# Attention scores as four 32-row matmul tiles in three accumulated passes, with score and product steps in strict turn

## The chip, the core and the metric

The kernel runs on one core of a Trainium2 chip. The metric is the time of one execution on the device, in microseconds. Five engines work side by side, each through its own list of instructions, and meet at semaphores: TensorE multiplies matrices, VectorE and ScalarE work on elements, GpSimd does memsets, index work and indirect transfers, and SyncE (SP) issues DMA transfers. TensorE reads from the on-chip memory SBUF (128 partitions) and writes to PSUM (128 partitions, 8 banks of 512 fp32 columns).

## The reference, cut to what matters

One layer on x of 1 x 256 x 64 x 64, so 256 channels and 4096 tokens: attention over tokens with 8 heads of 32 channels, then a mixture of 8 experts with 2 chosen per token.

```python
x = x + conv(_ln_c(x), w_qkv, w_proj, temperature)
t = tokens(x);  t = t + ffn(_ln_t(t), ...)          # top 2 of 8 experts, gelu

# conv:
q, k, v = split(einsum('oc,bcs->bos', w_qkv, xf))   # 8 heads, d = 32, 4096 tokens
q, k = l2norm(q), l2norm(k)
attn = softmax(einsum('bhsd,bhtd->bhst', q, k) * temperature)
out  = einsum('bhst,bhtd->bhsd', attn, v)
out  = einsum('oc,bchw->bohw', w_proj, out)
```

Everything is fp32. The change concerns the attention, that is 8 heads x 4096 queries x 4096 keys with a contraction over only 32 channels.

## The kernel before, in words

The program has three stages. `qkv_phase` computes q, k and v for 8 blocks of 512 tokens, `back_phase` holds the attention (function `attention`) and then the output projection, the norm and the routing, and `expert_phase` runs the experts over 37 tiles of 256 tokens.

**Split numbers.** TensorE takes q and k as fp32r. To keep accuracy, each is split into a high part and a low part, and a score is high x high + high x low + low x high. `qkv_phase` stores the parts to DRAM (`qk_parts`) and, for head 0, straight into the SBUF tiles `k_rows` and `q_rows` (L180 to L189, on SP). Before the change the three terms lie below each other in the 128 partitions: `k_rows` holds [high, high, low, ones] and `q_rows` [high, low, high, shift], 32 rows each. One matmul over 128 rows so gives the whole score, and a row of shift values x ones subtracts what keeps the exponential in range (L170 to L176, L394 to L401; for large temperatures only). Both tiles have two buffers, and the next head is loaded in one go (L544 to L559).

**Steps and units.** The attention walks over 16 sub-blocks: 8 heads x 2 sets of 2048 queries. A sub-block has 32 steps, one for each tile of 128 keys. A step has four query blocks of 512 and is cut into two units (halves) of two blocks. For each unit:

1. TensorE computes scores (L571): 2 matmuls, keys stationary (128 x 128), 512 queries moving, into two PSUM banks. There are three such score buffers (NS = 3), so a unit waits until the exponential of three units before is done (L568).
2. ScalarE computes exp from PSUM into `probs` in SBUF (L663), 1024 columns at once. There are six step buffers of `probs` (NP = 6), so ScalarE may run six steps ahead of those that read them.
3. TensorE computes products (L583) for a whole step: 4 matmuls, one for each query block, values stationary (128 keys x 32 channels). They are column tiles of the array (`tile_position=(0, j * D)`): four of them stand side by side and write 32 partitions each of one bank. They are plain fp32, and the trace shows each as two instructions.
4. VectorE adds the step's probabilities into a running sum (L698), 2048 columns, for the denominators. The 32 steps of a sub-block are summed in groups (GROUPS = [11, 11, 10]). A group's first add takes two tiles of `probs`, so a group of n steps costs n - 1 adds; each later add waits for the one before it (L696). At the end of a group TensorE sums over the partitions (L603, `denominators`, four column tiles), at the step that DEN_AFTER names.

Once in a sub-block ScalarE copies the finished products and denominators out of PSUM (L651, L655), TensorE transposes both (L611, L618), and VectorE inverts (L675) and normalises (L680).

**Order.** The order on TensorE is written out by hand (L623 to L643): three score units, one step of products, three score units, two steps of products. SP waits for scores of a whole head before it loads the head after the next (L557 to L559); then it loads what the later stages need (L879 to L896), into a part of SBUF whose layout `late_tensors` gives: it reuses the place of `k_rows`, `q_rows` and `v_tokens`.

Of the kernel before, what the change touches and what calls it, by code (L numbers as in the profile page):

```python
# [17 lines left out]
E = 8  # L18
# [12 lines left out]

LN_C_EPS = 1e-6
# [21 lines left out]
def qkv_phase(nc, x, w_qkv_t, temperature, qk_dram, shift_dram, v_sb, k_rows, q_rows):  # L54
# [18 lines left out]
    ROW_PARTS = [(HIGH, LOW, HIGH), (HIGH, HIGH, LOW)]  # L73
    STORES = 2 * CC + 2 * len(ROW_PARTS[0])
    with ExitStack() as ctx:
# [6 lines left out]
        temp_col = sb("temp_col", [HEADS, 1], F32)  # L82
        temp_neg = sb("temp_neg", [HEADS, 1], F32)
        temp_abs = sb("temp_abs", [HEADS, 1], F32)
        shift_col = sb("shift_col", [HEADS, 1], F32)
        shift_zero = sb("shift_zero", [HEADS, TB], F32)
        shift_rows = sb("shift_rows", [HEADS, TB], F32R)
# [26 lines left out]
        rows_set = sem("rows_set")  # L114
        shift_step = sem("shift_step")
        shift_stored = sem("shift_stored")
        shift_loaded = sem("shift_loaded")
# [43 lines left out]
        def _(sp):  # L161
# [5 lines left out]
            sp.dma_start(temp_col[:], temperature).then_inc(temp_loaded, DMA)  # L167
            sp.dma_start(temp_row[:, 0:HEADS], temperature.rearrange("h a -> a h").to_broadcast([P, HEADS])
                         ).then_inc(temp_loaded, DMA)
            sp.wait_ge(shift_step, 4)  # L170
            sp.wait_ge(rows_set, 2)
            for n in range(NB):
                sp.dma_start(shift_dram[:, n * TB:(n + 1) * TB].bitcast(F32), shift_rows[:].bitcast(F32)
                             ).then_inc(shift_stored, DMA)
                sp.dma_start(q_rows[3 * D:3 * D + 1, 0, n * TB:(n + 1) * TB].bitcast(F32),
                             shift_rows[0:1].bitcast(F32)).then_inc(shift_loaded, DMA)  # L176

            def store(i, u):
                tokens = bass.ds((2 * i + u) * TB, TB)
                for kind, rows in enumerate((q_rows, k_rows)):  # L180

                    sp.wait_ge(low_ready, START + 2 * Q * (2 * i + u) + 2 * (Q - 1) + kind + 1)
# [8 lines left out]
            with sp.Fori(0, NB // 2 - 1) as i:  # L191
                for u in range(2):
                    sp.wait_ge(cen_ready, 2 * i + u + 1)
                    sp.dma_start(x_blk[:, u], x_blocks[:, :, bass.ds((2 * i + u + 2) * TB, TB)]
                                 ).then_inc(x_loaded[u], DMA)
                    store(i, u)
            for u in range(2):
                store(NB // 2 - 1, u)
            for buffer_stored in stored:
                sp.wait_ge(buffer_stored, START + DMA * STORES * NB // 2)  # L200
            sp.wait_ge(shift_stored, DMA * NB)
            sp.wait_ge(shift_loaded, DMA * NB)

        @block.gpsimd
        def _(pool):
# [4 lines left out]

            pool.wait_ge(ident_set, 2)
# [78 lines left out]
        def _(act):  # L290
# [16 lines left out]
            def high(n, i, u, q):  # L307
                for kind in range(2):
                    act.wait_ge(turned, START + 2 * n + kind + 1)
                    act.wait_ge(stored[u], START + DMA * STORES * i)  # L310
# [56 lines left out]
        def _(dve):  # L367
# [5 lines left out]
            nc.vector.memset(shift_zero[:], 0.0)  # L373
# [8 lines left out]
            def x_low(i, u):  # L382
# [10 lines left out]
            dve.wait_ge(temp_loaded, DMA * 2)  # L393
            nc.vector.tensor_scalar(temp_neg[:], temp_col[:], -1.0, None, ALU.mult).then_inc(shift_step, 1)  # L394
            dve.wait_ge(shift_step, 1)
            nc.vector.tensor_tensor(temp_abs[:], temp_col[:], temp_neg[:], ALU.max).then_inc(shift_step, 1)
            dve.wait_ge(shift_step, 2)
            nc.vector.tensor_scalar(shift_col[:], temp_abs[:], EXP_SAFE, -1.0, ALU.max, ALU.mult).then_inc(shift_step, 1)
            dve.wait_ge(shift_step, 3)
            nc.vector.tensor_scalar(shift_rows[:], shift_zero[:], shift_col[:], EXP_SAFE, ALU.add, ALU.add  # L400
                                    ).then_inc(shift_step, 1)  # L401
# [85 lines left out]
QB = 4  # L487
SB = HW // (QB * TB)
# [3 lines left out]
def attention(nc, sem, psum, ident, ones, qk_dram, shift_dram, v_sb, k_rows, q_rows, probs, group_sum, out_raw,  # L492
# [7 lines left out]
    GROUPS = [11, 11, 10]  # L500
# [4 lines left out]
    DEN_AFTER = [14, 25, 2]  # L505
# [20 lines left out]
    even_loaded = sem("even_loaded")  # L526
    odd_loaded = sem("odd_loaded")
# [12 lines left out]
    head_loaded = [even_loaded, odd_loaded]  # L540
    LOADS = 6 * DMA

    def sync(sp):
        def load(h):  # L544
            u = h % 2
            for rows, part in ((0, 0), (D, 0), (2 * D, 1)):
# [14 lines left out]
    def tensor(pe):  # L561
# [61 lines left out]
        for n in range(NSB):  # L623
            unit, step = UNITS * n, KT * n
            for _ in range(KT // 3):
# [3 lines left out]
                if step > 0:  # L629
                    products(step - 1)  # L630
# [948 lines left out]
```

## Time and profile before

| | us |
|---|---|
| median of 3 runs (lowest, highest) | 1825.18 (1824.41, 1825.73) |
| the profiled execution | 1824.68 |
| its span | 1822.9 |
| busy in the span: PE (TensorE) | 1745.0 (96%) |
| DVE (VectorE) | 1477.4 (81%) |
| ACT (ScalarE) | 1331.7 (73%) |
| POOL (GpSimd) | 237.7 (13%) |
| L663, exponentials, 1024 of them | 967.8 |
| L698, adds to a sum, 416 of them | 953.5 |
| L571, score matmuls, 2048 of them | 594.8 |
| L583, product matmuls, 4096 of them | 513.1 |

Busy is the time in which at least one instruction of the engine (or of the line) was under way. Matmuls are pipelined, so several of them overlap, and a busy TensorE needn't be at its peak. PEld is TensorE's loading of stationary operands, and PEclk the granted share of TensorE's clock of 2.4 GHz, 0.975 over the whole span. The profile is of one execution; shares are averages over stages that have different limits, and the attention (139.75 to about 1255 us) is by far the longest of them.

### The profile page before, as it was taken

How to read it: one execution, taken by the hardware profiler on the slowest of the kernel's cores; microseconds unless marked ns; L12 is line 12 of the kernel's file. 1: busy time of each engine (PE TensorE's matmuls, PEld its weight loads, DVE VectorE, ACT ScalarE, POOL GpSimd, SP SyncE). 2: the span in 40 equal slices, each digit the busy share in tenths (PEclk: the TensorE clock that was granted, in tenths of full speed). 3: DMA queues.
4: the chain of work that ended last, by engine and by line, in shares of the span. 5: the costliest groups of instructions: out<-in, count | busy, mean ns of one | idle time of the engine just before them, and what ended most of it. 6: DMA issues, size and time to landing. Idle time of an engine off the chain costs nothing. (4 is left out here: it accounts for less than half of the span.)

```text
span 1822.9 us, 30487 instructions
## 1 busy us (share of the span) xinstructions
PE 1745.0 (96%) x11420; PEld 1076.1 (59%) x11421; DVE 1477.4 (81%) x1419; ACT 1331.7 (73%) x1756; POOL 237.7 (13%) x242
## 2 busy tenths in 40 slices
PE   8979999999999999999999999999749999999997
PEld 6864444444444444444444444445749999999997
DVE  6867999999999999999999999998775555455543
ACT  4548888889889888888888888884206665655543
POOL 3000000000000000000000000000004544455544
PEclk9989999999999999999999999999859999999998
DMA  3663003003002002002002002004314433344223
GB/s 111 210 223 75 3 1 67 4 1 68 3 1 65 6 1 65 6 1 62 10 1 62 9 1 82 1 1 151 126 27 114 93 64 76 79 92 92 44 44 41
DMA packets 59742, 99.56 MB, mean 55 GB/s; under 512 B 11061, under 2 KB 41525, under 8 KB 58165
## 3 DMA queue, kind: packets, MB, share of 16 engines
q1 hardware_dynamic: 45244, 78.21, 14.7%
q0 software_dynamic: 14400, 20.01, 6.7%
q8 instruction: 65, 1.06, 0.3%
q14 instruction: 33, 0.27, 0.1%
HBM read 59.75 MB, written 35.29 MB: 52 GB/s over the span
## 5 line engine op out<-in xcount | busy, mean ns | idle before, releaser
L663 ACT ACTIVATE probs<-psum 128x1024 f32<-128x1024 f32 x1024 | 967.8, 1036 | 129.7 <-PE psum L571 122.4
L698 DVE TENSOR_TENSOR group_sum<-group_sum,probs 128x2048 f32<-128x2048 f32 x416 | 953.5, 2292 | 41.9 <-ACT probs L663 1.9
L571 PE MATMUL psum<-q_rows,k_rows 128*128 128x512 f32 x2048 | 594.8, 418 | 11.0 <-POOL ident L919 10.9
L571 PEld LDWEIGHTS psum<-q_rows,k_rows 128*128 128x128 f32 x2048 | 350.7, 188 | 372.4 <-ACT probs L663 303.2
L583 PE MATMUL psum<-probs,v_tokens 128*32 128x512 f32 x4096 | 513.1, 601 | 0.0
L1439 ACT ACTIVATE h_raw<-ps_h,b_cur 128x256 f32<-128x256 f32 x296 | 122.3, 464 | 158.8 <-PE ps_h L1390 156.5
L583 PEld LDWEIGHTS psum<-probs,v_tokens 128*32 128x32 f32 x4096 | 98.8, 109 | 222.9 <-issue 169.3
L1489 DVE TENSOR_TENSOR h_parts<-h_raw,h_parts 128x512 fp32r<-128x512 f32 x148 | 102.4, 693 | 133.9 <-ACT h_parts L1444 133.9
L1344 POOL DMA_INDIRECT out<-y,s_cols x74 | 120.2, 1625 | 62.1 <-DVE y L1504 39.6
L922 POOL MEMSET dump_zero<- 128x512 f32 x1 | 0.5, 533 | 970.3 <-PE psum L571 970.3
L1390 PE MATMUL ps_h<-xt_parts,w_first 128*128 128x256 f32 x960 | 120.6, 285 | 1.9 <-DVE xt_parts L1476 1.5
L1390 PEld LDWEIGHTS ps_h<-xt_parts,w_first 128*128 128x128 f32 x960 | 118.3, 191 | 2.7 <-issue 2.7
L1402 PE MATMUL ps_y<-w_first,h_parts 128*128 128x256 f32 x960 | 118.3, 282 | 0.0
L1402 PEld LDWEIGHTS ps_y<-w_first,h_parts 128*128 128x128 f32 x960 | 114.6, 188 | 0.0
L698 DVE TENSOR_TENSOR group_sum<-probs 128x2048 f32<-128x2048 f32 x48 | 109.7, 2285 | 5.6 <-ACT probs L663 5.6
L1402 PE MATMUL ps_y<-w_parts,h_parts 128*128 128x256 f32 x816 | 100.7, 282 | 0.0
L1390 PE MATMUL ps_h<-xt_parts,w_parts 128*128 128x256 f32 x816 | 100.7, 282 | 0.0
L1444 ACT ACTIVATE h_parts<-h_raw 128x512 fp32r<-128x512 f32 x148 | 93.6, 632 | 7.6
L1390 PEld LDWEIGHTS ps_h<-xt_parts,w_parts 128*128 128x128 f32 x816 | 99.1, 188 | 0.0
L1402 PEld LDWEIGHTS ps_y<-w_parts,h_parts 128*128 128x128 f32 x816 | 97.6, 189 | 0.0
L1500 DVE TENSOR_TENSOR y_bias<-ps_y,b_all 128x512 f32<-128x512 f32 x37 | 25.5, 690 | 82.0 <-PE ps_y L1402 82.0
L1322 POOL DMA_INDIRECT x_slots<-tok,g_cols x74 | 75.8, 1024 | 42.3 <-POOL g_cols L1330 30.7
(170 smaller groups left out, 1043.2 us busy)
## 6 DMA issues: line engine op xcount, KB each, us to landing
qk_parts<-parts SPq DMA_DIRECT2D x32, 512.0 KB, 3.4
w_raw<-W SPq DMA_DIRECT2D x16, 1024.0 KB, 5.7
k_rows<-qk_parts SPq DMA_DIRECT2D x21, 512.0 KB
q_rows<-qk_parts SPq DMA_DIRECT2D x7, 1024.0 KB
x_blk<-x SPq DMA_DIRECT2D x8, 512.0 KB, 3.7
x_blk<-x_rows SPq DMA_DIRECT2D x8, 512.0 KB, 5.2
out<-x_res SPq DMA_DIRECT2D x8, 512.0 KB, 3.3
tok<-x_tok SPq DMA_DIRECT2D x8, 512.0 KB, 3.6
```

The costliest lines, as they stand in the source:

```text
L571: mm = nc.tensor.matmul(ps_s[:, unit % NS, j * TB:(j + 1) * TB], k_rows[:, h % 2, kt * P:(kt + 1) * P], q_rows[:, h % 2, q0:q0 + TB], star ...
L583: mm = nc.tensor.matmul(ps_o[j * D:(j + 1) * D, :], v_sb[:, kt, h * D:(h + 1) * D], probs[:, m % NP, j * TB:(j + 1) * TB], start=kt == 0, ...
L663: nc.scalar.activation(probs[:, m % NP, half * HQ:(half + 1) * HQ], ps_s[:, unit % NS], ACT.Exp).then_inc(exp_done, 1)
L698: nc.vector.tensor_tensor(group_sum[:, (NG * n + g) % 2], first, probs[:, m % NP], ALU.add).then_inc(add_done, 1)
L1322: nc.gpsimd.indirect_dma_start(out=x_slots[:, c], out_offset=None, in_=tok_dram[:, :], in_offset=bass.IndirectOffsetOnAxis(ap=columns[:, c ...
L1344: nc.gpsimd.indirect_dma_start(out=acc_dram[:, :], out_offset=bass.IndirectOffsetOnAxis(ap=s_cols[:, c:c + 1], axis=0), in_=y[:, c], in_of ...
L1390: mm = nc.tensor.matmul(ps_h[:, jb, k], w1[u][:, a, c, j * P:(j + 1) * P], xt[:, b, c], start=n == 0, stop=n == CC * len(TERMS) - 1)
L1402: mm = nc.tensor.matmul(ps_y[:, s], h[:, a, j, s * P:(s + 1) * P], w2[u][:, b, j], start=j == 0 and n == 0 and s == 0, stop=j == HJ - 1 an ...
L1439: last = nc.scalar.activation(h_raw[:, jb % 2, k], ps_h[:, jb, k], ACT.Gelu, bias=b1_cur[:, u, j:j + 1])
L1444: nc.scalar.activation(h[:, HIGH, jb * PAIR:(jb + 1) * PAIR], h_raw[:, jb % 2], ACT.Copy).then_inc(h_high, 1)
L1489: nc.vector.tensor_tensor(h[:, LOW, jb * PAIR:(jb + 1) * PAIR], h_raw[:, jb % 2], h[:, HIGH, jb * PAIR:(jb + 1) * PAIR].bitcast(F32), ALU. ...
L1500: nc.vector.tensor_tensor(y_bias[:], ps_y[:], b2_all[:, bass.ds(e, 1)].to_broadcast([P, CH, C]), ALU.add).then_inc(bias_added, 1)
```

## The change

Scores are no longer one matmul over 128 rows. The four query blocks of a step each get a strip of 32 rows of the array (`tile_position=(j * D, 0)`), with the keys' high and low parts stored in all four strips, and the three terms become three passes that accumulate in PSUM. Twelve matmuls of 32 rows a step stand in the place of four of 128. Unit by unit order goes: a step's scores wait once, for the exponential that frees its second buffer, and TensorE takes the scores of step m and the products of step m - 1 in turn. The shift becomes the exponential's bias, so the rows of ones, their memsets on GpSimd and the shift's stores go. The groups are now four of eight steps. Keys have one buffer and are reloaded in four quarters as they come free; queries keep two. The first stage stores head 0 in the new form. The layout behind changes with the smaller tiles, and the two bias tables of the experts are now loaded after the last product.

```diff
@@ first stage, SP @@
-            sp.dma_start(temp_col[:], temperature).then_inc(temp_loaded, DMA)
...
-            sp.wait_ge(shift_step, 4)
-            sp.wait_ge(rows_set, 2)
-            for n in range(NB):
-                sp.dma_start(shift_dram[:, n * TB:(n + 1) * TB].bitcast(F32), shift_rows[:].bitcast(F32)
...
-                    for r, part in enumerate(ROW_PARTS[kind]):
-                        sp.dma_start(rows[r * D:(r + 1) * D, 0, tokens].bitcast(F32),
-                                     parts[0:D, u, kind, 0, part].bitcast(F32)).then_inc(stored[u], DMA)
+                    if kind == 0:
+                        j = b % QB
+                        sp.dma_start(q_rows[j * D:(j + 1) * D, 0, :, b // QB].bitcast(F32),
+                                     parts[0:D, u, kind, 0].bitcast(F32)).then_inc(stored[u], DMA)
+                    else:
+                        for j in range(QB):
+                            sp.dma_start(k_rows[j * D:(j + 1) * D, :, tokens].bitcast(F32),
+                                         parts[0:D, u, kind, 0].bitcast(F32)).then_inc(stored[u], DMA)
@@ first stage, GpSimd @@
-            nc.gpsimd.memset(q_rows[3 * D:, :].bitcast(F32), 0.0).then_inc(rows_set, 1)
-            pool.wait_ge(rows_set, 1)
-            nc.gpsimd.memset(k_rows[3 * D:, :].bitcast(F32), 1.0).then_inc(rows_set, 1)
@@ attention @@
-    GROUPS = [11, 11, 10]
+    GROUPS = [8, 8, 8, 8]
-    DEN_AFTER = [14, 25, 2]
+    DEN_AFTER = [12, 19, 27, 2]
+    CHUNKS = 4
+    KC = KT // CHUNKS
+    TERMS = [(0, 0), (0, 1), (1, 0)]
...
+        def load_k(h, c):
+            keys = slice(c * KC * P, (c + 1) * KC * P)
+            for j in range(QB):
+                sp.dma_start(k_rows[j * D:(j + 1) * D, :, keys].bitcast(F32),
+                             qk_dram[1, :, h * D:(h + 1) * D, keys].bitcast(F32).rearrange("a d t -> d a t")
+                             ).then_inc(k_loaded[c], DMA)
+
+        load_q(1)
+        for h in range(1, HEADS):
+            for c in range(CHUNKS):
+                sp.wait_ge(s_ready, HALVES * (STEPS * h - KT + KC * (c + 1)))
+                load_k(h, c)
+            if h + 1 < HEADS:
+                load_q(h + 1)
@@ attention, TensorE @@
-            if unit >= NS:
-                pe.wait_ge(exp_done, unit - NS + 1)
-            for j in range(HQ // TB):
-                q0 = (s * QB + half * (HQ // TB) + j) * TB
-                mm = nc.tensor.matmul(ps_s[:, unit % NS, j * TB:(j + 1) * TB],
-                                      k_rows[:, h % 2, kt * P:(kt + 1) * P], q_rows[:, h % 2, q0:q0 + TB],
-                                      start=True, stop=True)
-            mm.then_inc(s_ready, 1)
+            if h > 0 and m % STEPS == 0:
+                pe.wait_ge(q_loaded[h % 2], 2 * QB * DMA * ((h + 1) // 2))
+            if h > 0 and s == 0 and kt % KC == 0:
+                pe.wait_ge(k_loaded[kt // KC], QB * DMA * h)
+            if HALVES * m + 1 >= NS:
+                pe.wait_ge(exp_done, HALVES * m + 1 - NS + 1)
+            for n, (a, b) in enumerate(TERMS):
+                for j in range(QB):
+                    unit = HALVES * m + j // (QB // HALVES)
+                    at = j % (QB // HALVES) * TB
+                    rows = slice(j * D, (j + 1) * D)
+                    mm = nc.tensor.matmul(ps_s[:, unit % NS, at:at + TB], k_rows[rows, a, kt * P:(kt + 1) * P],
+                                          q_rows[rows, h % 2, b, s], start=n == 0, stop=n == len(TERMS) - 1,
+                                          tile_position=(j * D, 0))
+                    if n == len(TERMS) - 1 and j % 2 == 1:
+                        mm.then_inc(s_ready, 1)
...
-        for n in range(NSB):
-            unit, step = UNITS * n, KT * n
-            for _ in range(KT // 3):
-                scores(unit)
-                scores(unit + 1)
-                scores(unit + 2)
...
+        scores(0)
+        for m in range(1, KT * NSB):
+            scores(m)
+            products(m - 1)
         products(KT * NSB - 1)
@@ attention, ScalarE @@
             nc.scalar.activation(probs[:, m % NP, half * HQ:(half + 1) * HQ], ps_s[:, unit % NS],
-                                 ACT.Exp).then_inc(exp_done, 1)
+                                 ACT.Exp, bias=shift[:, m // STEPS:m // STEPS + 1]).then_inc(exp_done, 1)
@@ back_phase, SP @@
-            sp.dma_start(b1_all[:], b1.rearrange("e p j -> p e j")).then_inc(biases_loaded, DMA)
-            sp.dma_start(b2_all[:], b2.rearrange("(a e) c -> a e c", a=1).to_broadcast([P, E, C])
-                         ).then_inc(biases_loaded, DMA)
...
             sp.dma_start(w2_raw[:], W2[0].rearrange("(j p) o -> p j o", p=P)).then_inc(weights_loaded, DMA)
+            sp.dma_start(b1_all[:], b1.rearrange("e p j -> p e j")).then_inc(biases_loaded, DMA)
+            sp.dma_start(b2_all[:], b2.rearrange("(a e) c -> a e c", a=1).to_broadcast([P, E, C])
+                         ).then_inc(biases_loaded, DMA)
```

## Rows read from the trace of the kernel before

**Rows 1.** Windows: stretch, span, busy us (instructions) by engine, PEclk, DMA share, GB/s.

```profile
277.00:287.00 10.00, 10.00 (x63) 4.30 (x66) 9.69 (x5) 9.65 (x12) 0.00 (x0) 1.00 0.97 206
...
200.00:1000.00 800.00, 800.00 (x4800) 341.53 (x4796) 769.88 (x359) 708.08 (x763) 0.00 (x0) 1.00 0.11 24
1400.00:1823.00 423.00, 407.14 (x3420) 406.03 (x3418) 204.73 (x390) 236.99 (x501) 203.98 (x209) 0.99 0.35 69
```

**Rows 2.** Timeline of DVE: start, us, engine, line, instruction, count, [idle before, releaser].

```profile
513.45 0.68 DVE L680 TENSOR_TENSOR out_all<-psum,rden 128x512 f32<-128x512 f32 x1
...
518.64 21.46 DVE L698 TENSOR_TENSOR group_sum<-group_sum,probs 128x2048 f32<-128x2048 f32 x9
540.02 2.29 DVE L698 TENSOR_TENSOR group_sum<-probs 128x2048 f32<-128x2048 f32 x1
...
1238.65 16.67 DVE L698 TENSOR_TENSOR group_sum<-group_sum,probs 128x2048 f32<-128x2048 f32 x7
```

**Rows 3.** Timeline of PE in narrow windows, the same columns, merged within each window.

```profile
139.75 4.87 PE L571 MATMUL psum<-q_rows,k_rows 128*128 128x512 f32 x12 [10.95 <-POOL ident L919]
...
494.02 1.07 PE L583 MATMUL psum<-probs,v_tokens 128*32 128x512 f32 x8
...
495.87 0.50 PE L571 MATMUL psum<-q_rows,k_rows 128*128 128x512 f32 x1
...
497.14 0.39 PE L571 MATMUL psum<-q_rows,k_rows 128*128 128x512 f32 x1
...
499.31 1.67 PE L571 MATMUL psum<-q_rows,k_rows 128*128 128x512 f32 x6
500.91 1.07 PE L583 MATMUL psum<-probs,v_tokens 128*32 128x512 f32 x8
...
502.32 1.64 PE L571 MATMUL psum<-q_rows,k_rows 128*128 128x512 f32 x6
503.89 1.93 PE L583 MATMUL psum<-probs,v_tokens 128*32 128x512 f32 x16
...
1245.30 0.73 PE L571 MATMUL psum<-q_rows,k_rows 128*128 128x512 f32 x2
...
1246.42 1.06 PE L583 MATMUL psum<-probs,v_tokens 128*32 128x512 f32 x8
1247.42 1.19 PE L571 MATMUL psum<-q_rows,k_rows 128*128 128x512 f32 x4
```

**Rows 4.** Timeline of ACT, the same columns.

```profile
487.00 2.86 ACT L663 ACTIVATE probs<-psum 128x1024 f32<-128x1024 f32 x3 [0.18 <-DVE group_sum L698]
...
490.21 2.89 ACT L663 ACTIVATE probs<-psum 128x1024 f32<-128x1024 f32 x3
...
1246.15 1.95 ACT L663 ACTIVATE probs<-psum 128x1024 f32<-128x1024 f32 x2 [0.67 <-PE psum L571]
1248.27 1.94 ACT L663 ACTIVATE probs<-psum 128x1024 f32<-128x1024 f32 x2 [0.17 <-PE psum L571]
```

**Rows 5.** Timeline of PEld, the same columns.

```profile
502.29 0.30 PEld L571 LDWEIGHTS psum<-q_rows,k_rows 128*128 128x128 f32 x2
...
503.89 0.16 PEld L583 LDWEIGHTS psum<-probs,v_tokens 128*32 128x32 f32 x8 [0.37 <-issue]
...
1250.26 0.14 PEld L583 LDWEIGHTS psum<-probs,v_tokens 128*32 128x32 f32 x4 [0.72 <-ACT probs L663]
```

**Rows 6.** Groups by line, 200 to 1000 us: count | busy us, mean ns | idle before.

```profile
L663 ACT ACTIVATE probs<-psum 128x1024 f32<-128x1024 f32 x739 | 699.0, 1036 | 91.9 <-PE psum L571 85.1 <-DVE group_sum L698 5.9
```

**Rows 7.** Timeline of SP, end of the first stage.

```profile
130.27 2.81 SPq L188 DMA_DIRECT2D q_rows<-parts  x3
```

**Rows 8.** Timeline of SP, around the end of the attention.

```profile
1115.30 2.75 SPq L890 DMA_DIRECT2D b_all<-b  x1
...
1256.48 0.38 SPq L899 DMA_DIRECT2D out<-x_res  x1
```

More of the change, by code:

```diff
@@ L166, in _, with store @@
             sp.dma_start(x_blk[:, 1], x_blocks[:, :, TB:2 * TB]).then_inc(x_loaded[1], DMA)
-            sp.dma_start(temp_col[:], temperature).then_inc(temp_loaded, DMA)
             sp.dma_start(temp_row[:, 0:HEADS], temperature.rearrange("h a -> a h").to_broadcast([P, HEADS])
                          ).then_inc(temp_loaded, DMA)
-            sp.wait_ge(shift_step, 4)
-            sp.wait_ge(rows_set, 2)
-            for n in range(NB):
-                sp.dma_start(shift_dram[:, n * TB:(n + 1) * TB].bitcast(F32), shift_rows[:].bitcast(F32)
[L174 to L182, printed above, removed]
+            def store(b, u):
+                tokens = slice(b * TB, (b + 1) * TB)
+                for kind in range(2):
+                    sp.wait_ge(low_ready, START + 2 * Q * b + 2 * (Q - 1) + kind + 1)
                     for c in range(CC):
@@ L309, in high @@
                     act.wait_ge(turned, START + 2 * n + kind + 1)
-                    act.wait_ge(stored[u], START + DMA * STORES * i)
+                    act.wait_ge(stored[u], START + DMA * (STORES) * i)
                     nc.scalar.activation(parts[:, u, kind, :, HIGH, q * ST:(q + 1) * ST], ps_turn[:, kind],
@@ L485, with attention @@
 ROW = C + TOP_K
-QB = 4
-SB = HW // (QB * TB)
 TS = TB // P
-def attention(nc, sem, psum, ident, ones, qk_dram, shift_dram, v_sb, k_rows, q_rows, probs, group_sum, out_raw,
+def attention(nc, sem, psum, ident, ones, qk_dram, shift, v_sb, k_rows, q_rows, probs, group_sum, out_raw,
               den_raw, rden, out_all, marks):
@@ L525, in attention @@
     ps_den = psum[:, 7]
-    even_loaded = sem("even_loaded")
-    odd_loaded = sem("odd_loaded")
+    k_loaded = [sem(f"k{c}_loaded") for c in range(CHUNKS)]
+    q_loaded = [sem(f"q{s}_loaded") for s in range(2)]
     s_ready = sem("s_ready")
@@ L561, in tensor, with scores @@
     def tensor(pe):
-        def scores(unit):
-            m, half = unit // HALVES, unit % HALVES
+        def scores(m):
             h, s, kt = m // STEPS, m // KT % SB, m % KT
-            if h > 0 and m % STEPS == 0 and half == 0:
-                pe.wait_ge(head_loaded[h % 2], LOADS * ((h + 1) // 2))
-            if unit >= NS:
-                pe.wait_ge(exp_done, unit - NS + 1)
-            for j in range(HQ // TB):
-                q0 = (s * QB + half * (HQ // TB) + j) * TB
-                mm = nc.tensor.matmul(ps_s[:, unit % NS, j * TB:(j + 1) * TB],
-                                      k_rows[:, h % 2, kt * P:(kt + 1) * P], q_rows[:, h % 2, q0:q0 + TB],
-                                      start=True, stop=True)
-            mm.then_inc(s_ready, 1)
+            if h > 0 and m % STEPS == 0:
[5 more added lines that the diff above has]
+            for n, (a, b) in enumerate(TERMS):
+                for j in range(QB):
+                    unit = HALVES * m + j // (QB // HALVES)
[6 more added lines that the diff above has]
+                        mm.then_inc(s_ready, 1)
@@ L590, in products @@
                 denominators(n, 1)
-            if kt == DEN_AFTER[2] and n > 0:
-                denominators(n - 1, 2)
+            if kt == DEN_AFTER[2]:
+                denominators(n, 2)
+            if kt == DEN_AFTER[3] and n > 0:
+                denominators(n - 1, 3)
             if kt == TURN_DEN_AFTER and n > 0:
@@ L1521, in program @@
     qk_dram = nc.dram_tensor("qk_parts", [2, 2, C, HW], F32R, kind="Internal").ap()
-    shift_dram = nc.dram_tensor("shift", [HEADS, HW], F32R, kind="Internal").ap()
     tok_dram = nc.dram_tensor("tok", [HW, ROW], F32, kind="Internal").ap()
@@ L1530, in program @@
         tile_bounds = sb("tile_bounds", [P, E + 1], I32)
+        shift = sb("shift", [P, HEADS], F32)
         with ExitStack() as early:
```

114 lines of the change are left out of this document (37 added, 77 removed).

## The prediction

> **What bounds the kernel now.** I read the busy time by stretch first, then VectorE's timeline, then TensorE's, then the moments at which one engine releases another.
>
> From 200 to 1000 us TensorE is busy all the time, VectorE 769.88 of 800 us and ScalarE 708.08 [rows 1]. Three engines are close together, so the busy shares don't name the bound. VectorE's timeline does [rows 2]. Nine adds of one group take 21.46 us and one takes 2.29, so they follow each other every (21.46 - 2.29) / 8 = 2.40 us. The next group's first add comes 2.21 us after the one before it (540.02 - 518.64 - 8 x 2.40), as it reads two probability tiles and no sum. A sub-block (32 steps) has three such first adds in 29: 26 x 2.40 + 3 x 2.21 + 0.4 (the norm at 513.45, in which one add comes later) = 69.4 us. The sub-blocks last just that: first score matmul at 139.75, last exponential over at 1248.27 + 1.94 = 1250.21 [rows 3, 4], so 1110.46 / 16 = 69.40. The attention is VectorE's chain of adds. TensorE comes close behind it, and ScalarE has room.
>
> **What changes on VectorE.** With GROUPS [8, 8, 8, 8] a sub-block has 28 adds, four of them first ones: 24 x 2.40 + 4 x 2.21 + 0.4 = 66.8 us. If VectorE stayed the bound, this would give 2.6 us in each of 16 sub-blocks, 42 us in all. So the question is whether the other two engines can follow at 66.8 / 32 = 2.09 us a step.
>
> **What changes on TensorE.** Per step (one key tile, four query blocks) go 4 score matmuls of 512 columns; 12 come, in three passes of four tiles. A pass of four tiles that run together costs what one matmul costs; the trace has no row-tiled matmul. The nearest row is the product matmuls, four column tiles together: 16 of them take 1.93 us, four waves of about 0.44, with their 8 weight loads issued in 0.16 us [rows 3, 5]. Bounds for a step's scores: three bare streams of 512 columns at 2.4 GHz, 0.64 us, and twelve in a row, 0.34 + 10 x 0.23 + 0.33 = 2.97 us. I take the value nearest the products, four at once.
>
> Then scores cost as three full-height matmuls do now. The first of a run lasts 0.34 to the second, since its weight load isn't hidden (0.73 for two, one is 0.39) [rows 3]; the next spacing is 0.23 (six in 1.67: (1.67 - 0.34 - 0.39) / 4); from the last to the first product 0.33 (500.91 - 499.31 - 0.34 - 4 x 0.23). Scores hold TensorE for 0.34 + 0.23 + 0.33 = 0.90 us. Products to the next scores take 1.00 (1246.42 to 1247.42), with denominators between 1.85 (494.02 to 495.87), with four transposes 1.41 (500.91 to 502.32) [rows 3]. TensorE alone would need 32 x 1.90 + 4 x 0.85 + 2 x 0.41 = 65.0 us a sub-block.
>
> The Trainium skill (TensorEngine Tiling (Array Packing), Key Properties) says that a change of tiling mode drains the array. The trace agrees in kind: 0.33 from a score to a product against 0.23 between scores [rows 3]. The change has two such switches in each step where before there were four in three steps; the 0.90 and the 1.00 hold them already.
>
> **The new chain, which I think decides.** Before, each score unit (half a step) waits for the exponential three units back. Now scores(m+1) as a whole waits until exponential 2m is over, as unit 2m+3 takes its buffer, and exponential 2m+2 can't start before the last pass of scores(m+1). So one exponential out of two and one scores step alternate, and nothing overlaps them:
> - exponential over to TensorE's weight load: 0.05 (1250.21 to 1250.26) [rows 4, 5];
> - first matmul to the end of the third pass's second tile, where unit 2m+2 is announced: 0.34 + 0.23 + 0.39, and 0.01 for the second tile behind the first, = 0.97;
> - its end to the exponential: 0.12 (1245.30 + 0.73 to 1246.15, where ScalarE waited for it) [rows 3, 4];
> - the exponential itself: 1.03 (mean 1036 ns) [rows 6].
>
> Together 2.17 us a step, more than VectorE's 2.09 and TensorE's 1.90. ScalarE's odd exponential (0.91 after the even one: 1.94 - 1.03) lies inside, and is over at 1.94; products(m) start right after it, at 0.91 from the start of scores(m+1), and end 0.26 before the next scores are due.
>
> Four steps of a sub-block have denominators behind the products: 0.91 + 1.85 = 2.76. Two have transposes: 0.91 + 1.41 = 2.32; the copy of denominators (some 0.47 of ScalarE, as the output's below) falls behind one of them and is covered. The output's copy splits a pair of exponentials, 1.38 apart instead of 0.91 (487.00 + 2.86 - 1.03 to 490.21) [rows 4]: products wait to 1.38, and the step lasts 2.38. The chain is closed, so each delay pushes all that follows; before, the buffers and VectorE's backlog took it up. A sub-block: 25 x 2.17 + 4 x 2.76 + 2 x 2.32 + 2.38 = 72.3 us against 69.4. Sixteen: +46.6 us.
>
> **The rest.** ScalarE's bias operand replaces a row of ones in the matmul, in the same instruction; at nothing. The loads grow from 3.1 to 5 MB a head, as keys are stored four times, and keys have one buffer: a quarter is reloaded when its last scores are done, 24 steps (over 50 us) before it is needed. A head's load now fills 0.97 of the DMA engines for 10 us [rows 1], so a quarter of 1 MB needs some 4: no wait. Without that cover it would cost those 4 us, 28 times.
>
> SP in the first stage: the shift's 16 small stores and the wait for two memsets go, but TensorE wasn't waiting for them. Behind the last block stand, besides the qk stores, three row stores for queries (2.81, 0.94 each) and three for keys [rows 7]; afterwards one row store for queries and four for keys, each of twice the data. At 0.94 each SP is done 0.9 us earlier; at double, 3.8 later. I take +1.2. At the end VectorE is now 5.1 us behind (its last add ends at 1238.65 + 16.67 = 1255.32, the exponentials at 1250.21) [rows 2, 4]; with room in each step it ends one add, 2.4, behind: -2.7. The bias loads move behind the wait for the last product. The longer holds SP for 2.75 us, and the first result store comes 6.3 us behind the last exponential today [rows 4, 8]; they fit between, or delay that store by some 3 us where VectorE is earlier, and nothing waits for it before two blocks on. At nothing.
>
> Sum: the profiled run took 1824.68 us (span 1822.9), the median is 0.50 more. 1824.68 + 46.6 + 1.2 - 2.7 = 1869.8, and 1870 against the median of 1825.18.
>
> **Rivals.**
> - *The chain is shorter and VectorE sets the end again.* It decides at 25c + 18.1 = 69.4, so at a step of c = 2.05, 0.12 less than mine. Between c = 2.05 and 1.95 the gain grows to 42 us: 1784. For it: of my 0.97 only 0.64 is streaming; 0.11 is the first weight load, the rest the matmul's tail, which a 32-row tile may not need in full. Against: the load's exposure and the tail are in every row that waited like this. The faster side lies here.
> - *Weight loads or issue in the way.* Full-height loads start 0.11 apart when nothing hides them (0.30 for two of 0.19) [rows 5]. If twelve go in turn, the tenth is there at 1.07; 1.07 + 0.39 + 1.20 (the chain's other links) = 2.66 a step. TensorE's scores would hold it 1.28 + 0.33 = 1.6, so 3.45 at denominators, 3.0 at transposes, and the copy's step 2.9: 66.5 + 13.8 + 6.0 + 2.9 = 89.2, +317 us, 2140. For issue, the densest long stretch shows 6838 instructions in 423 us, 0.062 each [rows 1]; 1360 in a sub-block would be 84.3, +239 us, 2063. Against both: column tiles issue 8 loads in 0.16 [rows 5]. The Trainium skill (TensorE: Matmul & The Clock Gate, LDWEIGHTS) holds that a load's time goes by its columns, so a 32-row one saves nothing; the same page (Part 3, The mechanism) lets loads of other row groups overlap, and no run here shows either for row tiles.
> - *The tiles don't run together*, so the change doesn't do what it says: 2.97 + 1.00 a step, 32 x 3.97 + 4.2 = 131.3, +990 us, 2815. The column tiles speak against it.
>
> **Chances.** My forecast 0.52, by itself 1835 to 1905 (c within 0.09). The shorter chain 0.28: 0.20 of it faster by over 0.2% (which is about what a measurement of this kernel can tell from no change), 0.08 within. Loads or issue 0.15, tiles in turn 0.05. Slower by over 0.2%: 0.52 + 0.15 + 0.05 = 0.72. The range, 1795 to 1950, leaves out some 0.06 of full gains below and 0.14 above, and holds loads that are in the way by a quarter.
>
> **What would show it.** Right: exponentials in pairs, even ones 2.17 apart; ScalarE idle before the even ones for TensorE's scores, about 0.2; VectorE idle before most adds for ScalarE; 0.97 from a step's first score matmul to the end of the tenth; longer steps at denominators. Wrong: a score step of over 1.2 us (loads, issue or tiles in turn), or adds still 2.40 apart with VectorE never waiting (chain shorter). A wait of TensorE for a DMA at a head's start, or a granted clock of 1.2 GHz within attention, would be a cause that I have left out.

## The result, and the profile after

The changed kernel takes 1949.81 us (median of 4 runs, 1946.45 to 1952.51) against 1824.91 for the kernel before: 1.068 times as long, 95% interval 1.0667 to 1.0694. The forecast was 1870, so the sign was right and the size was not: 125 us more came where 45 were expected. That this still lies inside the stated range, by 0.2 us, is luck: the upper end was that far out for weight loads in the way, which did not come.

The windows of the kernel after, with the columns of [rows 1], show that none of TensorE, VectorE and ScalarE is full any more:

```profile
200.00:1000.00 800.00, 719.64 (x7048) 266.69 (x7044) 670.41 (x311) 713.38 (x686) 0.00 (x0) 1.00 0.15 34
```

TensorE is busy 720 of 800 us where it was 800, VectorE 670 where it was 770. The granted clock rounds to 1.00, the level of 2.4 GHz, as before: the kernel mostly waits more, at full speed. Four short exceptions are shown below.

The attention lasts from 141.60 to 1376.48 us: 1234.88 / 16 = 77.2 us a sub-block against 69.4. That is 124.4 us more; the first stage ends 1.85 later, and what follows the last exponential is 4.6 us shorter (568.1 against 572.7). The sum, 121.7, is the difference of the two spans (1944.6 against 1822.9).

The groups by line of the kernel after, 200 to 1000 us, with the columns of [rows 6] (the exponential is now on L641, scores L562, products L575, adds L676):

```profile
L641 ACT ACTIVATE probs<-psum,shift 128x1024 f32<-128x1024 f32 x665 | 707.2, 1113 | 86.6 <-PE psum L562 54.4 <-DVE group_sum L676 2.4
L676 DVE TENSOR_TENSOR group_sum<-group_sum,probs 128x2048 f32<-128x2048 f32 x249 | 570.6, 2292 | 40.1 <-ACT probs L641 18.6 <-DVE group_sum L676 0.5
L676 DVE TENSOR_TENSOR group_sum<-probs 128x2048 f32<-128x2048 f32 x42 | 96.3, 2292 | 89.6 <-ACT probs L641 89.6
```

VectorE now stands idle for ScalarE, and an exponential takes 1113 ns where [rows 6] has 1036. TensorE's timeline, a run of ordinary steps (the columns of [rows 3]):

```profile
565.63 0.97 PE L562 MATMUL psum<-q_rows,k_rows 32*128 32x512 f32 x12 [0.19 <-ACT probs L641]
566.53 1.16 PE L575 MATMUL psum<-probs,v_tokens 128*32 128x512 f32 x8
567.88 0.97 PE L562 MATMUL psum<-q_rows,k_rows 32*128 32x512 f32 x12 [0.19 <-ACT probs L641]
```

Twelve score matmuls take 0.97 us, what four full-height ones would by the prediction's working; products follow 0.90 after the first (566.53 - 565.63). In each of these steps TensorE then waits for an exponential, and the steps are 2.25 apart (567.88 - 565.63). Its weight loads, the columns of [rows 5], are out of the way: twelve in 0.53 us, while matmuls run.

```profile
565.62 0.53 PEld L562 LDWEIGHTS psum<-q_rows,k_rows 32*128 32x128 f32 x12 [1.10 <-ACT probs L641]
```

ScalarE's timeline, the same columns as [rows 4]: a stretch of ordinary steps, and a sub-block's start with the output's copy (L629):

```profile
528.32 2.36 ACT L641 ACTIVATE probs<-psum,shift 128x1024 f32<-128x1024 f32 x2
530.58 0.59 ACT L629 ACTIVATE out_raw<-psum 128x512 f32<-128x512 f32 x1
531.05 1.12 ACT L641 ACTIVATE probs<-psum,shift 128x1024 f32<-128x1024 f32 x1
533.30 2.12 ACT L641 ACTIVATE probs<-psum,shift 128x1024 f32<-128x1024 f32 x2 [1.13 <-PE psum L562]
...
562.21 15.64 ACT L641 ACTIVATE probs<-psum,shift 128x1024 f32<-128x1024 f32 x14 [0.73 <-PE psum L562]
```

Fourteen exponentials in 15.64 us are seven pairs. A pair takes 2.12 (last line but one), so its second starts 1.01 after its first (2.12 - 1.11), where it was 0.91; and pairs are (15.64 - 2.12) / 6 = 2.25 apart. The chain that the prediction drew has every link, with one of them longer: 0.97 + 0.12 + 1.11 + 0.05 = 2.25, where 1.03 stood for 1.11.

The first four lines hold the step that costs most, 3.74 us from one even exponential (at 528.32 + 2.36 - 1.12 = 529.56) to the next (533.30); TensorE's timeline at the same place shows why:

```profile
528.82 0.64 PE L562 MATMUL psum<-q_rows,k_rows 32*128 32x512 f32 x8
531.22 1.07 PE L575 MATMUL psum<-probs,v_tokens 128*32 128x512 f32 x8 [1.76 <-ACT out_raw L629]
532.21 0.97 PE L562 MATMUL psum<-q_rows,k_rows 32*128 32x512 f32 x12
```

The scores are done at 529.5, but the new sub-block's first products overwrite the output's buffer and must wait for ScalarE's copy, which stands behind the sub-block's third exponential. The next scores, already free to go, are queued behind those products. ScalarE is idle for 1.13 us as a result.

At four of the fifteen copies (at about 300, 686, 1071 and 1150 us) more is lost. Right behind the wait, TensorE's granted clock falls to the lower level of 1.2 GHz for a while. The windows of one such stretch and of the undisturbed one above (columns of [rows 1]), and TensorE's scores in the first:

```profile
299.40:303.50 4.10, 4.07 (x28) 1.20 (x28) 2.29 (x1) 1.95 (x2) 0.00 (x0) 0.58 1.05 209
531.20:535.30 4.10, 3.79 (x40) 1.31 (x40) 2.29 (x1) 2.97 (x3) 0.00 (x0) 1.00 0.01 4
...
300.77 1.65 PE L562 MATMUL psum<-q_rows,k_rows 32*128 32x512 f32 x12
```

Twelve score matmuls take 1.65 us there in place of 0.97, and the steps around such a copy last some 1.1 us longer in sum, 4.5 us for the four. TensorE had stood idle 1.77 us before this one; the undisturbed copies have the same wait, so the wait alone doesn't decide. The prediction had named a clock of 1.2 GHz within the attention as a cause that it left out: it is one, but a small one.

Steps at denominators are 2.85 apart (2.76 expected), those with transposes 2.58 by TensorE's scores (2.32 expected).

### The profile page after: what moved, and what is told of

It reads as the page before. It is cut to its first block and busy times, and to the rows that moved or that the text cites. A ratio compares the mean times of both kernels' runs of the same rounds, so it can differ in the third digit from the quotient of the medians.

```text
span 1944.6 us, 38900 instructions
## 1 busy us (share of the span) xinstructions
PE 1743.0 (90%) x15644; PEld 1009.5 (52%) x15645; DVE 1441.4 (74%) x1402; ACT 1451.3 (75%) x1756; POOL 231.3 (12%) x240
## 5 line engine op out<-in xcount | busy, mean ns | idle before, releaser
L641 ACT ACTIVATE probs<-psum,shift 128x1024 f32<-128x1024 f32 x1024 | 1088.7, 1113 | 134.6 <-PE psum L562 85.1
L676 DVE TENSOR_TENSOR group_sum<-group_sum,probs 128x2048 f32<-128x2048 f32 x384 | 880.0, 2292 | 62.4 <-ACT probs L641 28.8
L575 PE MATMUL psum<-probs,v_tokens 128*32 128x512 f32 x4096 | 583.9, 609 | 26.8 <-ACT out_raw L629 26.6
L562 PE MATMUL psum<-q_rows,k_rows 32*128 32x512 f32 x6144 | 502.6, 428 | 106.3 <-ACT probs L641 93.4
L562 PEld LDWEIGHTS psum<-q_rows,k_rows 32*128 32x128 f32 x6144 | 259.0, 185 | 564.8 <-ACT probs L641 497.2
L676 DVE TENSOR_TENSOR group_sum<-probs 128x2048 f32<-128x2048 f32 x64 | 146.7, 2292 | 139.7 <-ACT probs L641 139.7
L575 PEld LDWEIGHTS psum<-probs,v_tokens 128*32 128x32 f32 x4096 | 113.9, 108 | 218.4 <-issue 160.0
L1299 POOL DMA_INDIRECT x_slots<-tok,g_cols x74 | 75.8, 1024 | 42.4 <-POOL g_cols L1307 30.8
```

Source lines behind the costliest of these rows:

```text
L562: mm = nc.tensor.matmul(ps_s[:, unit % NS, at:at + TB], k_rows[rows, a, kt * P:(kt + 1) * P], q_rows[rows, h % 2, b, s], start=n == 0, sto ...
L575: mm = nc.tensor.matmul(ps_o[j * D:(j + 1) * D, :], v_sb[:, kt, h * D:(h + 1) * D], probs[:, m % NP, j * TB:(j + 1) * TB], start=kt == 0, ...
L641: nc.scalar.activation(probs[:, m % NP, half * HQ:(half + 1) * HQ], ps_s[:, unit % NS], ACT.Exp, bias=shift[:, m // STEPS:m // STEPS + 1]) ...
L676: nc.vector.tensor_tensor(group_sum[:, (NG * n + g) % 2], first, probs[:, m % NP], ALU.add).then_inc(add_done, 1)
L1299: nc.gpsimd.indirect_dma_start(out=x_slots[:, c], out_offset=None, in_=tok_dram[:, :], in_offset=bass.IndirectOffsetOnAxis(ap=columns[:, c ...
```

## The experiments

Each kernel is compared with the kernel before, run alongside on the same chip: 1825.45 for the first four, 1825.48 for the next four, 1823.32 for the last three. What a kernel saves against the changed kernel is taken from that one's median of 1949.81, whose four runs spread over 6 us, so such a difference is good to a few us and not to tenths. The theory after the result: the closed chain of scores and even exponential sets the time, ScalarE's bias operand lengthens the exponential in it, and the output's copy holds one step a sub-block. The rivals: VectorE, or something of the row tiles themselves.

### The bias operand, taken away and added

`e1_no_bias` is the changed kernel with its subtraction of the shift left out:

```diff
-                                 ACT.Exp, bias=shift[:, m // STEPS:m // STEPS + 1]).then_inc(exp_done, 1)
+                                 ACT.Exp).then_inc(exp_done, 1)
```

> The changed kernel without the bias operand on the exponential (the subtraction of the shift is left out). Theory: the bias operand makes each exponential longer (1.11 us against 1.03 before), and one exponential out of two lies on the closed chain of a step. Then the mean of an exponential falls to 1.03, the normal step from 2.25 to 2.17, and the time by 512 x 0.08 = 41 us, to about 1909. Rival: the exponentials are longer because ScalarE reads PSUM while four row tiles write four banks; then they stay at 1.11 and the time at 1950.

Measured: 1903.36 us (ratio 1.043, 1.0412 to 1.0447), 46.4 less than the changed kernel. ScalarE's group and timeline:

```profile
L641 ACT ACTIVATE probs<-psum 128x1024 f32<-128x1024 f32 x692 | 673.1, 1024 | 118.9 <-PE psum L562 112.0 <-DVE group_sum L676 6.9
...
567.38 1.94 ACT L641 ACTIVATE probs<-psum 128x1024 f32<-128x1024 f32 x2 [0.23 <-PE psum L562]
569.54 1.94 ACT L641 ACTIVATE probs<-psum 128x1024 f32<-128x1024 f32 x2 [0.22 <-PE psum L562]
```

The exponential falls from 1113 to 1024 ns, the step from 2.25 to 2.16 (569.54 - 567.38): the same 0.09, and 0.09 x 512 steps = 46.

`e2_before_bias` adds an operand of zeros to the kernel before, with the one memset that sets it:

```diff
-                                 ACT.Exp).then_inc(exp_done, 1)
+                                 ACT.Exp, bias=zero_col[:, 0:1]).then_inc(exp_done, 1)
```

> The kernel before with a bias operand (a column of zeros in SBUF) on the exponential, nothing else. Theory of the bias operand: the exponential's mean goes from 1036 to about 1115 ns and its spacing from 0.90 to 1.01; ScalarE then needs about 66 us of a sub-block's 69.4, so it has next to no slack left and the time grows a little, 1825 to 1860. Rival (contention with the row tiles): 1036 ns stays, 1825.

Measured: 1859.08 us (1.0182, 1.0165 to 1.0199), 33.6 more.

```profile
L665 ACT ACTIVATE probs<-psum,zero_col 128x1024 f32<-128x1024 f32 x718 | 740.0, 1122 | 52.9 <-PE psum L571 52.4 <-DVE group_sum L700 0.4
```

The operand costs 86 ns in this kernel too (1122 against 1036), even though ScalarE looked free there: 1024 x 0.086 = 88 us of exponential became 34 us of time. The two kernels together show that the price belongs to the operand and not to the row tiles.

### The output's copy

`e3_copy_early` moves the copy one exponential ahead in the changed kernel:

```diff
-    COPY_OUT_AFTER = 2
+    COPY_OUT_AFTER = 1
```

> The changed kernel with the copy of the finished products on ScalarE one exponential earlier (COPY_OUT_AFTER 1 in place of 2). Theory: the step of 3.74 us once in a sub-block is TensorE waiting for this copy before the next sub-block's first products, and the scores queued behind these start later; with the copy earlier the step falls to about 2.6, 1.2 to 1.5 us in each of 15 sub-blocks, 18 to 22 us in all: 1928 to 1932. Rival (that step is long for the loads of keys or for VectorE): within 5 us of 1950.

Measured: 1924.8 us (1.054, 1.0523 to 1.0558), 25.0 less, more than expected. The copy on ScalarE, and TensorE's first products:

```profile
523.59 0.60 ACT L629 ACTIVATE out_raw<-psum 128x512 f32<-128x512 f32 x1
524.24 1.06 PE L575 MATMUL psum<-probs,v_tokens 128*32 128x512 f32 x8 [0.51 <-ACT out_raw L629]
```

The wait falls from 1.76 to 0.51 us. The two steps around the copy take 2.49 and 2.26 in place of 2.26 and 3.74: 1.25 less, 18.8 us for 15 copies, as expected. What was not expected is that the four falls of the granted clock behind the wait go too, some 4.5 us: in this trace none shows at a copy. The rest is within the spread of the changed kernel's runs.

### The chain opened

`e4_split_wait` gives each half of a step's scores its own wait, so that the first half needs an exponential that was over half a step earlier:

```diff
-            if HALVES * m + 1 >= NS:
-                pe.wait_ge(exp_done, HALVES * m + 1 - NS + 1)
-            for n, (a, b) in enumerate(TERMS):
-                for j in range(QB):
...
+            for half in range(HALVES):
+                unit = HALVES * m + half
+                if unit >= NS:
+                    pe.wait_ge(exp_done, unit - NS + 1)
+                for n, (a, b) in enumerate(TERMS):
+                    for j in range(half * (QB // HALVES), (half + 1) * (QB // HALVES)):
...
+                mm.then_inc(s_ready, 1)
```

> The changed kernel with a step's scores given out half by half: strips 0 and 1 with their own wait (the exponential three units back), then strips 2 and 3 with theirs, so that the even exponential no longer stands between two scores steps. Theory (the closed chain of exponential and scores sets 2.25 us a step): the next bound is odd exponential over, products, scores, even exponential: 0.05 + 1.00 + 0.97 + 0.12 behind the odd one, 2.13 us a step. So about 0.12 x 25 = 3 us a sub-block, 48 us in all, 1890 to 1915. Rival (row-tiled scores, or ScalarE's and VectorE's own work, set the step): no change, 1950, or slower since two pairs of strips don't start together.

Measured: 1901.27 us (1.0413, 1.0395 to 1.043), 48.5 less. The score matmuls are now on L563:

```profile
615.24 0.98 PE L563 MATMUL psum<-q_rows,k_rows 32*128 32x512 f32 x12
616.15 1.17 PE L575 MATMUL psum<-probs,v_tokens 128*32 128x512 f32 x8
617.25 1.22 PE L563 MATMUL psum<-q_rows,k_rows 32*128 32x512 f32 x12
```

TensorE no longer waits ahead of the scores; the steps alternate between 2.01 and 2.23, since in every other one the second half waits in the middle (1.22 in place of 0.98). The edit also changes the order of the twelve matmuls, two strips through their three passes and then the other two. But a score step that doesn't wait still takes 0.98, so what was gained came from the waits: the closed chain was the bound.

### The order alone, and the sums alone

`e5_before_in_turn` has nothing of the row tiles. It is the kernel before, with full-height scores, put into the order of the change:

```diff
-        for n in range(NSB):
-            unit, step = UNITS * n, KT * n
...
+        scores(0)
+        scores(1)
+        for m in range(1, KT * NSB):
+            scores(2 * m)
+            scores(2 * m + 1)
+            products(m - 1)
```

> The kernel before with its own scores (128 rows, a wait for each half) but in strict turn: both halves of a step's scores, then the products of the step before. Theory: here no exponential stands alone between two scores steps, so the step is TensorE's own 1.12 + 1.00 = 2.12 us; with denominators and transposes 32 x 2.12 + 3 x 0.85 + 2 x 0.41 = 71.2 a sub-block against 69.4, and the wait for the output's copy appears as in the changed kernel (1.4 in 15 sub-blocks): +29 + 21 us, about 1875. Rival: strict turn costs nothing by itself and all of the loss is the row tiles and their wait: 1825.

Measured: 1874.94 us (1.027, 1.0253 to 1.0288), 49.5 more than before. TensorE's timeline:

```profile
600.50 1.19 PE L571 MATMUL psum<-q_rows,k_rows 128*128 128x512 f32 x4
601.63 1.06 PE L583 MATMUL psum<-probs,v_tokens 128*32 128x512 f32 x8
602.62 1.19 PE L571 MATMUL psum<-q_rows,k_rows 128*128 128x512 f32 x4
```

Its steps are 2.12, and 3.41 at the copy: "strictly in turn" costs about 50 us without any of the rest. Some 19 of them, (3.41 - 2.12) x 15, are the wait for the copy again. This kernel has each half's own wait from the start, so the closed chain isn't in it: its 2.12 are TensorE's own scores and products.

`e6_after_three_groups` goes back to three groups of adds in the changed kernel (GROUPS [11, 11, 10], DEN_AFTER [14, 25, 2]).

> The changed kernel with the sums in three groups (11, 11, 10) again. Theory (the closed chain sets the step and VectorE has room): one step with denominators less in a sub-block (2.85 to 2.25), 0.6 x 16 = 10 us less: 1940, in spite of 16 more adds on VectorE. Rival (VectorE still sets the end): one add of 2.40 more in each sub-block, 38 us more: 1988.

Measured: 1940.46 us (1.0635, 1.0618 to 1.0653), 9.4 less, although VectorE does one add more in each sub-block:

```profile
200.00:1000.00 800.00, 720.28 (x7008) 265.17 (x7004) 699.49 (x323) 717.24 (x689) 0.00 (x0) 0.99 0.15 34
```

One step with denominators fewer, (2.85 - 2.25) x 16 = 9.6, is about what it saves, where VectorE as the bound would have cost 38 more: it isn't the bound of the changed kernel.

`e9_before_four_groups` is the other way round: the kernel before with GROUPS [8, 8, 8, 8], so 28 adds in place of 29.

> The kernel before with the sums in four groups of eight (28 adds, four rounds of denominators), nothing else. Theory: VectorE's chain of adds sets the end there (69.4 us a sub-block, 66.8 with 28 adds), and TensorE, at some 67.9 with three rounds of denominators, takes over at 67.9 + 0.85 = 68.8: about 0.6 a sub-block, 10 us less, 1815 to 1820. Rival (TensorE already shares the bound, so a fourth round costs what it takes): 1830 to 1838.

Measured: 1842.06 us (1.0099, 1.0082 to 1.0116), 18.7 more where the prediction's arithmetic had less; the rival came nearer, and it too was short by 4 us. Its windows and waits (waiting engine, line, releaser: us in total, times, longest):

```profile
200.00:1000.00 800.00, 800.00 (x4813) 337.33 (x4814) 735.17 (x341) 695.35 (x751) 0.00 (x0) 1.00 0.11 24
...
ACT probs L665 <- PE psum L571: 103.9, 148, 1.8
...
DVE group_sum L700 <- ACT probs L665: 39.5, 56, 1.5
```

VectorE has 65 us of room in 800, and waits for ScalarE, which waits for TensorE; TensorE is busy throughout. So TensorE with its waits stood so close behind VectorE in the kernel before that an added round of denominators outweighs the add saved.

### Mending it

`e7_three_mended` puts the edits of the first, third and fourth kernels together.

> The changed kernel with the three edits together: no bias operand (the subtraction of the shift is left out), the output's copy one exponential earlier, and the scores' wait half by half. Theory: the chain left is odd exponential, products, scores, even exponential, 1.03 + 0.05 + 1.00 + 0.97 + 0.12 + 0.905 for two steps, 2.04 a step; with four steps of 2.8, two of 2.4 and 2.3 at the copy about 69.3 a sub-block, 1825. Rival (the three savings of 46, 25 and 48 us add up): 1831. Another: a further bound at 2.25 or 2.16 a step remains: 1880 or more.

Measured: 1829.77 us (1.002, 1.001 to 1.003; 10 runs). It saves 120.0 of the changed kernel's time; the three alone saved 46.4 + 25.0 + 48.5 = 119.9, the rival's sum (that the two agree to 0.1 is chance, given the spread). They are three separate costs, and 4.3 us over the kernel before is all that is left of the 125 (with the shift's subtraction left out).

`e8_products_two_behind` lets products follow two steps behind scores, so that a step's two exponentials have a whole step to finish (split wait, no bias; the denominators, the inverse and the norm one step later):

```diff
         scores(0)
-        for m in range(1, KT * NSB):
+        scores(1)
+        for m in range(2, KT * NSB):
             scores(m)
-            products(m - 1)
+            products(m - 2)
```

> Half by half waits, no bias operand (the subtraction of the shift is left out), and the products two steps behind the scores in place of one, so that TensorE waits for no fresh exponential before products; the output's copy stays after the third exponential, the inversion, the norm and the first two denominators come one step later. Theory: no closed chain is left over 2.03 a step (even exponential, 1.90 of TensorE, 0.97 + 0.12, 1.03, for two steps less one exponential), so VectorE with its 28 adds sets 66.8 to 68 us a sub-block: 1785 to 1805. Rival (row tiles hold TensorE longer than 0.90 where it is full): 1825 or more.

Measured: 1827.94 us (1.0016, 1.0007 to 1.0026; 10 runs). The expectation missed. The time is the rival's, but its reason can give only a small part: scores that don't wait hold TensorE for 0.92 (604.79 - 603.87) where it had 0.90, 0.02 a step. Ordinary steps are 2.03 apart as worked out, but the four steps with denominators take 2.77 and some others up to 2.85, and these were left out of that sum; a sub-block lasts 69.7 us. TensorE's timeline:

```profile
603.87 1.00 PE L563 MATMUL psum<-q_rows,k_rows 32*128 32x512 f32 x12
604.79 1.07 PE L575 MATMUL psum<-probs,v_tokens 128*32 128x512 f32 x8
605.79 1.20 PE L563 MATMUL psum<-q_rows,k_rows 32*128 32x512 f32 x12
...
609.73 1.04 PE L597 MATMUL psum<-group_sum,ones 128*32 128x512 f32 x8
```

TensorE has no gap here; what is left of its waiting is inside the scores, 0.20 in every other step, for the even exponential.

### Two sums taken in turn

In [rows 2] adds follow each other every 2.40 us though one takes 2.29, and first adds come after 2.21. `e10_before_two_sums` takes the kernel before and adds even key tiles into one sum and odd ones into another, so that an add waits for the last but one; 30 adds and two rounds of denominators a sub-block:

```diff
-            g = group_of[kt]
...
+            g, k = kt % 2, kt // 2
...
+                    dve.wait_ge(add_done, adds_through(m - 2))
+                    first = group_sum[:, g]
```

> The kernel before with two sums in turn over the whole sub-block: even steps into one, odd steps into the other (30 adds, two rounds of denominators), so that an add no longer waits for the one just before it. Theory: of the 2.40 us from one add to the next 0.19 is that wait (a first add comes after 2.21), so VectorE needs 30 x 2.21 + 0.4 = 66.7 and TensorE, with one round of denominators less, some 67.0: 67.2 to 68.2 a sub-block, 1790 to 1806. Rival (the 0.19 is the add's own time and comes back): 30 x 2.40 + 0.4 = 72.4, 1873.

Measured: 1815.28 us (0.995, 0.9934 to 0.9967), 8.0 less than before; 9 to 25 more was expected. VectorE's timeline and the windows:

```profile
594.49 22.10 DVE L692 TENSOR_TENSOR group_sum<-group_sum,probs 128x2048 f32<-128x2048 f32 x10
...
200.00:1000.00 800.00, 800.00 (x4752) 340.40 (x4752) 777.06 (x373) 711.97 (x769) 0.00 (x0) 1.00 0.11 24
```

Adds are (22.10 - 2.29) / 9 = 2.20 apart, 0.20 less. The sub-block is 68.7 us: TensorE, busy 800 of 800, doesn't come down to the 67 that was expected of it. Two things differ from the kernel before: the adds' spacing, and one round of denominators fewer on TensorE. The round alone was priced at 0.85 x 16 = 14 us, so it isn't shown that the 8.0 come of the spacing.

`e11_row_tiles_two_sums` does the same with row tiles, split wait, products two behind and no subtraction of the shift.

> The row-tiled kernel with half by half waits, products two steps behind and no bias operand (the subtraction of the shift is left out), and also with two sums in turn (30 adds, two rounds of denominators). Theory: the normal step stays at 2.03 (half of them held by the even exponential), two steps with denominators instead of four: 27 x 2.03 + 2 x 2.8 + 2 x 2.4 + 2.3 = 67.5 a sub-block, about 1793 to 1803, no better than the same sums with full-height scores. Rival (what is left in it is VectorE's wait between adds alone): 66.7, 1785 or less.

Measured: 1805.81 us (0.9906, 0.9889 to 0.9923), the fastest, though short of the 1793 to 1803 expected, and 9.5 less than the same sums with full-height scores where no difference was expected. It leaves out the subtraction, which matters only for temperatures above 64 in size, where the shift isn't zero. The windows:

```profile
200.00:1000.00 800.00, 800.00 (x7788) 316.93 (x7780) 784.01 (x377) 731.71 (x775) 0.00 (x0) 1.00 0.18 41
```

Its sub-block is 68.2 us. Which of its parts gives the 9.5 (the shorter scores step or the longer lag) was not separated.

## Why the prediction went wrong, point by point

- **That the tiles run together, and hold TensorE for 0.90 and 0.97: right,** to 0.01 us. The rival of the loads fell: the twelve go out in 0.53 us, while matmuls run, and one of them lasts 184 ns (the mean of its group) against 0.19 us for a full-height one. The Trainium skill (TensorE: Matmul & The Clock Gate, LDWEIGHTS) states that a load's time goes by its columns and not by its rows; the trace agrees. The same page (Part 3, The mechanism) lets loads for other row groups overlap with matmuls under way; the trace agrees with that too, by the 0.53 us.
- **The closed chain: right.** Its links are in the trace, and opening it saved 48.5 us (`e4_split_wait`). That the order by itself costs 49.5 in the kernel before (`e5_before_in_turn`), near the 46.6 that the forecast had for chain and long steps together, is no support for it: that kernel has no such chain, and is slowed by TensorE's own 2.12 and the copy.
- **"ScalarE's bias operand ... at nothing": the step that failed first.** The working looked at the matmul row that goes and took the exponential's 1036 ns over unchanged. It is 1113, and lies on the closed chain at full length: 46.4 us, the largest part of what the forecast missed. It should have been bounded like every operation that the trace didn't show. The Trainium skill (ScalarE: Activation LUTs, What ACT_TABLE_LOAD costs) states that each [128,1] pointer operand adds about 93 ns to an ACTIVATE; the runs show nearly that, 89 ns (1113 - 1024) and 86 (1122 - 1036).
- **"The step lasts 2.38" at the copy: the step that failed second, 3.74.** The prediction priced the copy by where it pushes the odd exponential, so by when products *can* start for their probabilities. It missed that a sub-block's first products also wait for the copy itself, and that the scores queue behind them on TensorE. Moving the copy gave back 25.0 us, with the falls of the clock that followed the wait.
- **Together.** 1949.8 - 46.4 - 25.0 = 1878.4, against a forecast of 1870. The steps at denominators have no part in the 8 us left: without the operand they are 2.76 (`e1_no_bias`), as forecast. Those with transposes are 2.49 there where 2.32 was forecast, twice in each of 16 sub-blocks: 5 us. TensorE's timeline of `e1_no_bias` shows where:

```profile
529.56 0.66 PE L605 MATMUL psum<-ident,den_raw 128*128 128x128 f32 x4
530.14 0.97 PE L562 MATMUL psum<-q_rows,k_rows 32*128 32x512 f32 x12
```

The scores start 0.58 behind the first transpose; the forecast took 0.41 (1.41 - 1.00) over from the kernel before, where full-height scores followed full-height transposes. That the change of tile form costs the 0.17 fits this, but no run tested it. Of the remaining 3 us, 1.8 are the attention's first two steps, 2.86 and 3.45, at a granted clock of 0.51 from 142 to 150 us, behind 12.56 us without work for TensorE; the rest I didn't follow up.
- **VectorE's chain as the bound of the kernel before: too simple.** That its adds were 2.40 apart all along was so, but TensorE was as near: one add fewer with one round of denominators more made the kernel before slower by 18.7 us (`e9_before_four_groups`). Nor did the 42 us of "if VectorE stayed the bound" come when the changed kernel's chain was opened and its operand taken out, with the same 28 adds (1827.94, `e8_products_two_behind`). This did not move the forecast itself, but it is what the rival on the faster side stood on, so that, looking back, 0.28 was much for it.
- **Loads and ends: about right.** No wait for a DMA shows in the attention; the first stage came 1.85 later (1.2 forecast), and the end was shorter by 4.6 (2.7 forecast): VectorE's last add ends 2.6 behind the last exponential, as foreseen, and what gave the other 1.9 stays open.

## What to carry to other kernels

When an order of work is made strict, write down the loop of waits that it closes (who waits for whom until it comes back to the start): every link in it then costs its full length at every step, so a tenth of a microsecond in an operand is priced by the number of steps (46 us here, and 34 where the loop was not closed). Wherever an engine works in order, ask of each of its waits what stands queued behind it, at the first step of a block as well as the middle ones. And before counting on the gain of a shorter bound, change that one thing alone: here the next engine stood right behind.

## What was not expected of the hardware

- An operand for the bias makes a 128x1024 exponential longer by 0.086 to 0.089 us.
- An add into its own sum follows the one before after 2.40 us; into another sum, after 2.20. The 0.20 is the wait for the result, not work.
- Three passes of four 32-row tiles, twelve matmuls, take 0.97 us. The prediction had worked this out, but no row of the kernel before showed it.
- Of fifteen waits of TensorE of about 1.8 us at the copy, four were followed by a granted clock of 1.2 GHz, at which the same twelve matmuls took 1.65 us, and eleven were not.
- A store of rows from one SBUF tile to another holds its queue nearly as long for twice the data: 0.85 us for the one of the queries and 4.25 for the four of the keys (SP's timeline after, its columns as in [rows 7]), against 0.94 each before. So SP wasn't held longer by the doubled stores.

```profile
130.96 0.85 SPq L176 DMA_DIRECT2D q_rows<-parts  x1
...
133.74 4.25 SPq L180 DMA_DIRECT2D k_rows<-parts  x4
```
